# The last units and the slab's own attention as one written order of blocks; Wout folded into the pseudo-inverse product; four staging buffers

### Which function is being tuned?

```python
x  = hidden                        # (2, 2048, 128)
xn = layernorm(x)
# branch A: Nystrom attention, 16 heads of 8, 64 landmarks, keys of the whole sequence
a  = softmax(q @ k_l.T) @ (pinv(softmax(q_l @ k_l.T)) @ (softmax(q_l @ k.T) @ v))   # per head
A  = a.reshape(b, n, 128) @ Wout + bout
# branch B: six layers on its own stream, y = xn at first
for i in range(6):
    y = local_attention(shift(y) @ Wqkv[i]; 16 heads of 64, window 32, q and k normed, rotary) @ Wo[i] + y
    h, gate = split(layernorm_affine(shift(y)) @ W1[i] + b1[i])
    y = (h * gelu(gate)) @ W2[i] + b2[i] + y
out = x + A + y
```

### What does the change do?

- The pieces of every `step` become functions of a unit; for steps up to the last unit their order is the same. Behind it, each engine runs one written list of pieces: the drain of units 55 to 61, the five own tiles and the final transposes are interleaved by hand, and are no longer held to steps.
- `yp` goes. Y (128 x 128) is transposed once, and multiplied with Wout per pair of heads at the start of the long block (`y_turn`, `y_folds`, two copies); an own tile is then eight products `p1T x yw` straight into the output, and the copy `oTa` and the product with `awout` are gone. `p1T` has two buffers, laid in `rc`.
- The last block with its own start goes: each tile is transposed, added and stored on its own as soon as its layer-5 result is there (5 DMAs).
- `stage` has 4 buffers instead of 2; `wo_sb` and `w2_sb` have one per parity of the layer, so their loads are issued earlier.

```diff
-        stage = sb("stage", [P, 2, PIECE])
+        stage = sb("stage", [P, STAGES, PIECE])        # STAGES = 4
-        w2_sb = sb("w2_sb", [P, FK, D])
-        wo_sb = sb("wo_sb", [P, HEADS // 2, D])
+        w2_sb = sb("w2_sb", [P, 2, FK, D])
+        wo_sb = sb("wo_sb", [P, 2, HEADS // 2, D])
...
     (pseudo-inverse block, gpsimd)
-                        nc.gpsimd.memset(yp[:, :, :], 0.0).then_inc(y_zero, 1)
...
+                        for a in range(2):
+                            nc.gpsimd.tensor_scalar(wout2[:, a, :], awout[:, :], parity[:, a:a + 1], None, ALU.mult)
...
     (long block, sync)
-                                if 0 <= s < PIECES:
-                                    after(sp, w_low, PIECES * layer + s - 2)
-                                    load_wqkv(sp, layer, s)
+                                for i in range(PIECES):
+                                    if max(0, 2 * FIRST[layer - 1] + i - 2) == u.g:
+                                        load_wqkv(sp, layer, i)
...
-                                if u.g == 2 * FIRST[layer] + 4:
-                                    after(sp, y_mm, FIRST[layer] - 1)
+                                    after(sp, y_mm, final_unit(layer - 2) // 2)      # at s == 9, with w1
                                     load_wo(sp, layer)
-                                if u.g == 2 * FIRST[layer] + 8:
-                                    after(sp, f2_y, FIRST[layer] - 1)
+                                    after(sp, f2_y, final_unit(layer - 2) // 2)
                                     load_w2(sp, layer)
...
+                    for t in range(SLAB_TILES):
+                        after(sp, fin_add, t)
+                        sp.dma_start(out[t * P:(t + 1) * P, :], att[:, t, :]).then_inc(fin_out, 16)
...
     (long block, scalar: the own part)
-                            nc.scalar.copy(oTa[:, :], bT[:, 0:P]).then_inc(d_oT, 1)
+                    y_copy()
+                    pipeline(step, -1, 1)
+                    y_fold_copy()
+                    pipeline(step, 1, N_UNITS)
...
     (long block, tensor)
-                            nc.tensor.matmul(bS[:, 0:D], oTa[:, :], awout[:, :], start=True, stop=True).then_inc(d_y, 1)
...
-                                last = nc.tensor.matmul(bT[:, 0:P], yp[...][:, c * P:(c + 1) * P], p1T[:, c, :], ...)
+                    def y_turn():
+                        nc.tensor.transpose(bX[:, 0:P], yb[:, :], ident).then_inc(y_tr, 1)
+                    def y_folds():
+                        pe.wait_ge(y_T, 1)
+                        for i in range(4):
+                            r = slice(32 * i, 32 * i + 32)
+                            last = nc.tensor.matmul(bank[4 + i][:, P:3 * P], yT[r, :],
+                                                    wout2[r, :, :].rearrange("p a d -> p (a d)"), start=True, stop=True)
+                        last.then_inc(y_fold, 1)
+                    def own_weighted(t):
+                        pe.wait_ge(y_ready, 1)
+                        after(pe, d_pT, t)
+                        for c in range(PAIRS):
+                            last = nc.tensor.matmul(bT[:, 0:P], p1T[:, t % 2, c, :], yw[:, c, :], start=(c == 0), stop=(c == PAIRS - 1))
+                        last.then_inc(d_o, 1)
+                    def fin_turn(t):
+                        after(pe, f2_res, FIRST[DEPTH - 1] + t)
+                        after(pe, d_sub, SLAB_TILES - 1)
+                        after(pe, fin_add, t - 1)
+                        for h in range(2):
+                            at = (HALO_TILES + t) * P + h
+                            last = nc.tensor.transpose(bA[h][:, 0:64], xa[rows(h), at:at + P], ident[rows(h), rows(h)])
+                        last.then_inc(fin_mm, 1)
...
+                    y_turn()
+                    pipeline(step, -1, 1)
+                    y_folds()
+                    pipeline(step, 1, N_UNITS)
+
+                    k_turn(unit(60)); v_project(unit(61)); scores(unit(60)); weighted(unit(58)); own_scores(0)
+                    q_turn(unit(61)); xn_turn(unit(55)); project_out(unit(57)); p_turn(unit(59)); value(unit(55))
+                    own_scores(1); k_turn(unit(61)); x_turn(unit(57)); gate(unit(55)); scores(unit(61)); p_turn(unit(60))
+                    weighted(unit(59)); ffn_out(unit(55)); own_turn(0); own_scores(2); own_weighted(0); weighted(unit(60))
+                    own_turn(1); own_scores(3); p_turn(unit(61)); xn_turn(unit(57)); project_out(unit(58))
+                    project_out(unit(59)); own_weighted(1); own_scores(4); gate(unit(57)); x_turn(unit(59)); value(unit(57))
+                    own_turn(2); ffn_out(unit(57)); weighted(unit(61)); fin_turn(0); own_weighted(2); project_out(unit(60))
+                    project_out(unit(61)); xn_turn(unit(59)); fin_turn(1); own_turn(3); x_turn(unit(61)); value(unit(59))
+                    gate(unit(59)); own_weighted(3); xn_turn(unit(61)); fin_turn(2); ffn_out(unit(59)); own_turn(4)
+                    gate(unit(61)); fin_turn(3); value(unit(61)); own_weighted(4); ffn_out(unit(61)); fin_turn(4)
```

More of the change, by code:

```diff
@@ L726, in _ @@
                     def _(sp):
-                        for i in range(2, PIECES):
-                            after(sp, w_low, i - 2)
+                        for i in range(STAGES, PIECES):
                             load_wqkv(sp, 0, i)
@@ L848, in pieces_done, with tile, first_half, run @@
                 return PIECES * (layer + 1)
[L850 to L854, removed]
+            unit = attention_unit
+            def tile(u):
+                return u if u and u.half == 1 else None
+            def first_half(u):
+                return u if u and u.half == 0 else None
+            def run(block, u):
+                if u is not None:
+                    block(u)
+            def pipeline(step, first, end):
+                for s in range(first, end):
+                    step(lambda k: attention_unit(s - k) if 0 <= s - k < N_UNITS else None)
             with nc.Block() as block:
@@ L858, in _, with step @@
                 def _(sp):
-                    def step(at, own):
+                    def step(at):
                         u = at(0)
@@ new lines, in step @@
+                    def step(at):
+                        run(q_normal, at(1))
+                        run(k_sine, at(1))
+                        run(k_normal, at(1))
+                        run(low_and_tables, at(0))
+                        run(q_sine, at(0))
+                        run(x_low, first_half(at(-1)))
+                        run(p_normal, at(2))
+                    pipeline(step, -1, N_UNITS)
+                    k_sine(unit(61)); q_normal(unit(61)); k_normal(unit(61)); p_normal(unit(60)); own_normal(0); own_normal(1)
@@ L1093, in _, with gelu @@
-                    pipeline(step)
+                    def gelu(u):
+                        after(act, f2_gate, u.n)
+                        after(act, f2_h, u.n - 1)
+                        for k in range(FK):
+                            last = nc.scalar.activation(ge[0:FROWS[k], k, :], bX[0:FROWS[k], k * P:(k + 1) * P], ACT.Gelu,
+                                                        bias=par[0:FROWS[k], u.layer, B_GATE + k:B_GATE + k + 1])
+                        last.then_inc(f2_gelu, 1)
+                        nc.scalar.preload_act_table_set("natural_log_exp_and_others")
@@ new lines, in w_high_part @@
+                    def w_high_part(u):
+                        for layer in range(1, DEPTH):
+                            s = u.g - 2 * FIRST[layer - 1]
+                            c = slice((s - 1) * PIECE, s * PIECE)
+                            if 1 <= s <= PIECES:
+                                piece = PIECES * layer + s - 1
+                                act.wait_ge(w_in[piece % STAGES], 16 * (piece // STAGES + 1))
+                                for read in (q_mm, k_mm, v_mm):
+                                    after(act, read, final_unit(layer - 2))
+                                nc.scalar.copy(wqkv_hi[:, layer % 2, c], stage[:, piece % STAGES, :]).then_inc(w_high, 1)
@@ new lines, in p_copy, with k_copy @@
+                    def p_copy(u):
+                        after(act, pT_mm, u.g)
+                        after(act, av_mm, u.g - 2)
+                        for x in range(2):
+                            last = nc.scalar.copy(pT[rows(x), u.half, :, :, x, :], bX[rows(x), :].rearrange("p (i j q) -> p i j q", i=4, j=4))
+                        last.then_inc(pT_ready, 1)
+                    def k_copy(u):
+                        after(act, halo_ready, u.g)
+                        after(act, kT_mm, u.g)
+                        nc.scalar.copy(kb[:, u.half, :, WIN:WIN + P], bT[:, :].rearrange("p (c q) -> p c q", c=UP)).then_inc(kb_ready, 1)
@@ new lines, in own_p_copy, with step @@
+                    def own_p_copy(t):
+                        after(act, d_tr, t)
+                        after(act, d_o, t - 2)
```

(208 more changed lines are left out.)

746 lines of the change are left out of this document (273 added, 473 removed).

### Where does the old version spend its time?

One profiled execution on the slowest core, in us unless ns is written; L12 is line 12 of the kernel. 1 busy time (PEld: TensorE's weight loads), 2 busy tenths in 40 slices (PEclk: granted clock), 3 DMA queues, 4 the chain that ended last, 5 costly groups with the idle time before them and its releaser, 6 DMA issues. The chain is left out here.

```text
span 771.2 us, 26837 instructions; the slowest of 8 cores (766.4 to 771.2 us)
## 1 busy us (share of the span) xinstructions
PE 677.0 (88%) x10190; PEld 550.4 (71%) x10190; DVE 590.6 (77%) x1489; ACT 553.3 (72%) x1210; POOL 458.9 (60%) x456
## 2 busy tenths in 40 slices
PE   0789989679999989999999998999999999977675
PEld 0466679457778778887788777878788787856564
DVE  4765546578999978988898988989899989975431
ACT  1745544358788988899888989889888888863432
POOL 0410053588876877878787877867788666632010
PEclk9989999699999999999999999999999999998985
DMA  6400020034323342333424332333423332220000
GB/s 183 85 1 2 1 57 4 30 98 114 84 56 85 85 111 57 84 94 94 124 66 110 86 111 71 85 84 84 115 68 95 81 86 60 66 57 1 1 0 17
DMA packets 41488, 53.87 MB, mean 70 GB/s; under 512 B 12948, under 2 KB 19090, under 8 KB 41362
## 3 DMA queue, kind: packets, MB, share of 16 engines
q1 hardware_dynamic: 41362, 52.17, 26.5%
HBM read 19.31 MB, written 0.33 MB: 25 GB/s over the span
## 5 line engine op out<-in xcount | busy, mean ns | idle before, releaser
L1120 DVE TENSOR_TENSOR rc<-psum,tab 128x512 f32<-128x512 f32 x124 | 85.7, 691 | 32.4 <-issue 19.2
L943 POOL TENSOR_TENSOR rc<-rc,rs 128x512 f32<-128x512 f32 x62 | 79.3, 1279 | 43.4 <-DVE rs L1120 43.2
L909 POOL TENSOR_TENSOR qkn<-rc,r 128x512 f32<-128x512 f32 x62 | 64.7, 1043 | 53.8 <-DVE r L1245 53.8
L1280 PE MATMUL psum<-wqkv_hi,xs_hi 128*128 128x512 f32 x186 | 86.1, 463 | 7.4 <-DVE rs L1120 4.9
L1120 DVE TENSOR_TENSOR rs<-psum,tab 128x512 f32<-128x512 f32 x124 | 84.3, 680 | 0.0
L957 POOL TENSOR_TENSOR e<-e,rden 128x512 f32<-128x512 f32 x62 | 64.7, 1043 | 32.0 <-DVE rden L1212 32.0
L915 POOL TENSOR_TENSOR rc<-rc,rs 128x512 f32<-128x512 f32 x62 | 79.6, 1283 | 0.0
L1282 PE MATMUL psum<-wqkv_hi,xs_lo 128*128 128x512 f32 x186 | 75.1, 404 | 0.0
L1281 PE MATMUL psum<-wqkv_lo,xs_hi 128*128 128x512 f32 x186 | 75.1, 404 | 0.0
L1191 DVE TENSOR_REDUCE ss<-sq 128x16 f32<-128x1024 f32 x62 | 74.9, 1208 | 0.0
L1040 ACT COPY pT<-psum 64x512 f32<-64x512 f32 x124 | 72.0, 581 | 1.2 <-PE psum L1371 0.5
(11 more groups left out here) (193 smaller groups left out, 1731.4 us busy)
## 6 DMA issues: line engine op xcount, KB each, us to landing
v<-vtok SPq DMA_DIRECT2D x186, 128.0 KB, 2.4
stage<-in_L_ffn_Wqkv SPq DMA_DIRECT2D x36, 256.0 KB, 3.1
v<-vtok SPq DMA_DIRECT2D x124, 64.0 KB, 2.0
wo_sb<-in_L_ffn_Wo SPq DMA_DIRECT2D x6, 512.0 KB, 4.8
w_sb<-in_L_ffn_W SPq DMA_DIRECT2D x6, 341.0 KB, 3.4
xtok<-in_hidden SPq DMA_DIRECT2D x2, 512.0 KB, 5.1
consts<-in_constants SPq DMA_DIRECT2D x1, 849.0 KB, 11.0
w_sb<-in_L_ffn_W SPq DMA_DIRECT2D x6, 128.0 KB
```

Of the source, the lines that this page charges most:

```text
L909: nc.gpsimd.tensor_tensor(qkn[:, 0, :, :], rc[:, u.half, 0, :, :, :].rearrange("p h f d -> p h (f d)"), r[:, u.half, 0:UH].unsqueeze(2).br ...
L943: nc.gpsimd.tensor_tensor(whole, whole, rs[:, u.half, 0, :, :, :].rearrange("p h f d -> p (h f d)"), ALU.add)\
L1120: last = nc.vector.tensor_tensor(out, by_head, tab[:, u.layer % 2, i, u.t:u.t + 1, :].rearrange("p t (f d) -> p t f d", f=2) .broadcast_to ...
L1280: nc.tensor.matmul(out_bank, xs_hi[:, u.slot, :], wqkv_hi[:, lb, c], start=True, stop=False)
```

### How long did it take before?

| | |
|---|---|
| time, median of 3 runs | 775.58 us (775.28 to 778.35) |
| the profiled execution | 772.98 us, its span 771.2 us |
| spans of the 8 cores | 766.4 to 771.2 us |
| busy, whole span | PE 677.0 us (88%), DVE 590.6 (77%), ACT 553.3 (72%), POOL 458.9 (60%) |

### What did the forecast say?

The prediction took TensorE to bound the kernel up to the last unit, so the gain had to come from behind it. Sum: 775.6 - 23.6 (drain) - 2 (weight waits) + 1.5 (fold), about 751 us, range 741 to 761.

### Faster or slower?

Run time went down by 7.0%.

| | before | after |
|---|---|---|
| time, median | 776.97 us (775.28 to 778.59) | 722.53 us (721.55 to 732.66) |
| ratio | | 0.9304, 95% interval 0.9268 to 0.9339 |
| span of the slowest core | 771.2 us | 719.8 us |
| spans of all cores | 766.4 to 771.2 us | 715.8 to 719.8 us |

The account below looks back on a forecast made before the run.

Parts of the forecast that it names:

- the written order shortens the drain by filling TensorE's gaps: Behind the last unit: written lists fill TensorE's waits, 14.1 us for p1T copies and 6.5 us before the FFN's last product.
- three terms of the sum: Whole kernel: 23.6 us less in the drain, 2 us less from fewer weight waits, 1.5 us added by folding Wout.
- 1.5 us forecast as a cost: Ahead of the pipeline: the fold of Wout, with its two copies, may take 1.5 us back.
- 23.6 us for the drain as a whole: From the last unit to the end: some 72 us instead of 95.6, the last block's own start included.
- That leaves about 57 us of TensorE work: Drain: from busy 66.1 us, less 1.6 ahead of it, 2.4 for Wout's product and 4 to 5 from denser work.
- 2.61 us as the short figure of the own tile's product: Drain: an own tile's product takes 2.61 us, or 3.78 in a slower stretch; denser work brings most to the short figure.
- I estimate it 80 to 85% filled: Drain: TensorE's share of busy time, because the last tile's chain still hops between engines; about 69 us before the last store.
- fewer waits for weights at the layers' starts may give 2 us: Units, at the layers' starts: fewer waits for weights save 2 us, beside the drain's gain.
- The last add and store, forecast with 3 us: End of the drain: 3 us for the last add and store, which before began at 768.19 and took to the end.

### Why was the prediction wrong in size?

The forecast was 751 us with 741 to 761 as its range; the kernel took 722.53 us against 776.97 before. That the written order shortens the drain by filling TensorE's gaps was right; three terms of the sum were not. On core 0 the drain lost 16.1 us more than forecast, the stretch of the units 8.6 us more, and 1.5 us forecast as a cost did not show.

- **The main cause of the measured gain is the written order behind the last unit.** With that order alone taken back, and everything else of the change kept, the kernel took 761.79 us: 39.3 of the 54.4 us. The forecast had 23.6 us for the drain as a whole; on core 0 it measured 39.7 (95.3 to 55.6).
- **The step that failed first: "That leaves about 57 us of TensorE work".** It was 48.5 us. The forecast took 2.61 us as the short figure of the own tile's product and gave the denser work 4 to 5 us. But that 2.61 us piece ran partly slow itself. TensorE's clock is the last figure but two; this piece had 0.76 (first line), and the other four 0.50 to 0.58 (the slowest, 3.78 us, in the second line):

```profile
732.00:734.60 2.60, 2.57 (x17) 2.57 (x18) 0.82 (x3) 0.00 (x0) 1.90 (x1) 0.76 0.00 0
754.70:758.30 3.60, 3.60 (x17) 3.55 (x17) 0.00 (x0) 0.00 (x0) 0.00 (x0) 0.50 0.00 0
```

At the full clock the product takes 1.95 to 2.05 us, in the old form as in the new one (with the fold alone taken back, 80 instructions took 10.0 us, with it 9.9, and before 17.0; with the written order alone taken back and the fold kept, 17.0 again). The product with Wo, the products p x v and the FFN's first product, which the change leaves alone, shrank as well: 6.6 to 5.0, 5.4 to 4.6 and 7.7 to 6.6 us. The forecast put nothing for these; what is neither the own product nor the product with Wout lost some 6 us. In all TensorE's busy time fell by 15.7 us, where the forecast counted some 7.
- **The second: "I estimate it 80 to 85% filled".** Ahead of the last add and store it was 91% (48.5 of 53.3 us); of the whole stretch it was 87% (48.5 of 55.6), where the forecast had 57 of 72, or 79%. TensorE's idle time fell from 31.1 to 7.1 us. The last tile's chain does stand free at the end, but only single waits of at most 1.0 us are left between products; what comes ahead of that chain is nearly all covered by other tiles' work.
- The two are tied. A gap costs itself and then slow work behind it: before, with gaps of 1.1 to 3.7 us ahead of it, the product took 2.61 to 3.78 us. Of two cores of the kernel before that waited alike, one had a granted clock of 0.87 in the drain and took 92.1 us, the other 0.77 and 98.5 us, so equal gaps did not always cost the same. In the kernel with the written order taken back, 20 added transposes per own tile, which nothing reads, made it 4.8 us faster (757.03 against 761.79, with intervals that just touch), though it had more to do. The Trainium skill, "TensorE: Matmul & The Clock Gate", section "What's actually happening", says that the throttled clock is the default state and that activity releases it; the rows agree (0.50 to 0.76 during the five products behind the gaps, 1.00 in the drain with few gaps).
- **The third: "fewer waits for weights at the layers' starts may give 2 us".** It was 10.4 us on core 0, in seven steps at four of the layers' starts, and the whole stretch of the units lost 9.6 us on the mean of the eight cores. The forecast gave no row for its 2 us and held that the gain had to come from behind the last unit. On core 0 of the kernel before ScalarE waits 9.4 us in eight waits for a piece of Wqkv between 180 and 676 us. These waits were not slack, though TensorE and not ScalarE binds there: behind the piece in ScalarE's order stands the copy that TensorE's following transposes need, and in the longest case TensorE stood idle 1.89 us until it. With both parts of the loads' change taken back the kernel took 733.58 us, 11.1 more; with two staging buffers alone 727.16, with late loads of Wo and W2 alone 724.26, which is not told apart from the changed kernel. So the long steps come in full only when both are missing: then the piece has only two buffers and a large load ahead of it. ScalarE's waits for a piece were there with both taken back (13.4 us on core 0 from 150 us on) and on no core of the changed kernel.
- The fold's cost at the start, forecast as 1.5 us, did not show: the first projection began no later than before, and from there to the last one 527.1 us passed on the mean of eight cores, against 526.8 with the fold alone taken back. Its worth depends on the order: 5.0 us in the written one (727.52 without it), and next to nothing in the fixed steps, where core 0's drain took 94.9 us with the fold and without the last block's own start, and 95.3 before.
- The last add and store, forecast with 3 us, took 2.3 (the add begins at 715.4, the end is at 717.7). Its 3 us were the store alone; before, the last add began at 767.28, 3.9 us ahead of the end.

The parts taken back one by one add up to 55.4 us (39.3 us order, 5.0 fold, 11.1 loads), against 54.4 measured. That is no proof that nothing is left over: worked out from the ratios to the kernel before, the same three make about 60 us, and the fold's part depends on the order. The last block's own start was not tried by itself.

### What carries over to other kernels?

In the drain of this software pipeline the fixed step is what cost: when most of a step's pieces are empty, the few that are left wait for one another, and independent work of later tiles should be written between a tile's producer and its consumer. When the gain of closing gaps is summed, take each piece's duration from a stretch whose granted clock is 1.00, not the shortest one of the slow stretch. And a wait of an engine that does not bind is slack only if what that engine does next is not needed soon by the one that does.

### What did the runs show of the hardware?

TensorE did the 16 instructions of an own product in 1.95 to 2.05 us at a granted clock of 1.00, and in 3.78 us at 0.50. In one execution of the kernel before, cores with nearly the same waits differed in the drain's granted clock (0.87 and 0.77) and in its length (92.1 and 98.5 us). Work that nothing reads, put into gaps of 3.8 us, made a kernel faster by 4.8 us; behind 5.5 us of which TensorE was busy 2.4, the same work ran slow itself (4.39 in place of 2.35 us). In the changed kernel all 8 cores together held a granted clock of 1.00 over the 440 us from 200 to 640 us, with TensorE busy 418 to 429 us of them.
